# Eight-core LayerNorm, attention and ternary-FFN block on Trainium2: another order and other buffer counts in the first stage (statistics, normalising, transposes, Gram of Wk)

### Which function is being tuned?

```python
xn  = layernorm(x)                                   # no scale, no shift
q, k, v = split(xn @ Wqkv + bqkv, 3)
q   = q / norm(q);  k = k / norm(k)                  # over the 1024 features
kv  = sum over tokens of k * v                       # (4, 1, 1024)
attn = (q * kv) @ Wout + bout
h   = silu((xn @ w1.T) * s1) * ((xn @ w2.T) * s2)    # 4096 wide, ternary weights
h   = gelu((h @ h1.T) * a1);  h = gelu((h @ h2.T) * a2)
out = x + attn + (h @ w3.T) * s3
```

### Which lines change?

Eight x buffers in place of four and six transposed ones in place of four. The first three block rows of the Gram of Wk take their products as each weight tile lands, in banks of their own, and the other five follow; ScalarE takes the first three rows out, VectorE the other five. The loads of the second and third x tile wait for the third and fourth Wk tile. The bias load moves from the start to behind key form 8, the q weights from behind form 4 to behind form 8, the v weights from behind form 10 to behind form 26. In the chunk loop VectorE measures six chunks ahead, ScalarE normalises three ahead and evicts two ahead, TensorE transposes two ahead, each in a loop over single chunks where the loops of ScalarE and VectorE went over pairs.

```diff
 NCH = 32
 ROWLEN = 1028
-LEAD = 2
-NXS = 4
-NXT = 4
+NXS = 8
+NXT = 6
 MSCALE = 0.0625
...
         return 2 * n, 2 * n + 1
-    for i in range(DC):
-        use(("G", 0, i), *range(3 * (i % 2), 3 * (i % 2) + 3))
+    for i, banks in enumerate(((0, 1, 2), (3, 4), (5, 6), (0, 1), (3, 4), (2,), (5,), (7,))):
+        use(("G", 0, i), *banks)
     for g in range(NCH):
         use(("T", 0, g), 6 + g % 2)
...
         xt_ones = at(0, NCH * ROWLEN).rearrange("p (g e) -> p g e", g=NCH)[:, :, D:ROWLEN]
         wk = [at(33024 + kc * 1024, 1024) for kc in range(DC)]
-        xs = [at(33024 + j * 2048, 2048).bitcast(F32) for j in range(NXS)]
-        xT = [at(45856 + j * 1024, 1024) for j in range(NXT)]
+        xs = [at(lo, 2048).bitcast(F32) for lo in (33024, 35072, 37120, 39168, 51456, 53504, 65552, 67600)]
+        xT = [at(lo, 1024) for lo in (45856, 46880, 47904, 48928, 69648, 70672)]
         kt = [at(57344 + u * 2052, 2052) for u in range(4)]
         unread = at(49952, 1026).bitcast(BF16)[:, 0:1025]
...
         s_wk = sem("s_wk")
         s_tp, s_G, s_ev, s_U, s_kq, s_bb = sem("s_tp"), sem("s_G"), sem("s_ev"), sem("s_U"), sem("s_kq"), sem("s_bb")
-        s_diag_u = sem("s_diag_u")
+        s_form = sem("s_form")
         s_fill = sem("s_fill")
         s_w = [sem(f"s_w{j}") for j in range(NR)]
...
             kind, i, n = key
             if kind == "G":
-                return s_U, n + 1
+                return (s_U, n + 1) if n < 3 else (s_form, n - 2)
             if kind == "T":
                 return s_ev, n + 1
...
                 po.dma_start(out=slot(pos), in_=weight_source(*key)).then_inc(s_w[pos % NR], 16)
-            load(("bias", 0, 0))
             for pos, (kind, i, n) in enumerate(RING.items):
                 if kind in ("S1", "sw", "bias"):
                 if (kind, n) in (("q", 0), ("v", 3)):
-                    po.wait_ge(s_mm["k"], 4 if kind == "q" else 10)
+                    po.wait_ge(s_mm["k"], 8 if kind == "q" else 26)
+                if (kind, n) == ("q", 0):
+                    load(("bias", 0, 0))
                 if (kind, i, n) == ("w1", 0, 0):
                     po.wait_ge(s_xt, NCH)
...
             for g in range(NXS):
+                if g in (1, 2):
+                    sp.wait_ge(s_kt[g + 1], 16)
                 load_tokens(g)
                 if g == 0:
...
                     pe.wait_ge(*taken(old))
-            def weights_gram(i):
-
-                room(("G", 0, i))
+            def gram_step(i, e):
+
                 out, width = area(("G", 0, i)), row_width(i)
-                for e in range(DC):
-                    if i == 0 and e % 2 == 0:
-                        pe.wait_ge(s_kt[e // 2], 16)
-                    w = kt[e // 2][:, e % 2 * 1026:e % 2 * 1026 + 1025]
-                    for lo in range(0, width, 512):
-                        hi = min(lo + 512, width)
-                        m = pe.matmul(out[:, lo:hi], w[:, i * 128:(i + 1) * 128], w[:, i * 128 + lo:i * 128 + hi],
-                                      start=(e == 0), stop=(e == DC - 1))
-                m.then_inc(s_G, 1)
+                w = kt[e // 2][:, e % 2 * 1026:e % 2 * 1026 + 1025]
+                for lo in range(0, width, 512):
+                    hi = min(lo + 512, width)
+                    m = pe.matmul(out[:, lo:hi], w[:, i * 128:(i + 1) * 128], w[:, i * 128 + lo:i * 128 + hi],
+                                  start=(e == 0), stop=(e == DC - 1))
+                if e == DC - 1:
+                    m.then_inc(s_G, 1)
+
+            def weights_gram():
+
+                for u in range(4):
+                    pe.wait_ge(s_kt[u], 16)
+                    if u < 3:
+                        for e in (2 * u, 2 * u + 1):
+                            for i in range(3):
+                                gram_step(i, e)
+                for i in range(3):
+                    gram_step(i, 6)
+                    gram_step(i, 7)
+                for i in range(3, DC):
+                    room(("G", 0, i))
+                    for e in range(DC):
+                        gram_step(i, e)
             def transpose_chunk(g):
...
                 pe.wait_ge(s_ev, g + 1)
                 if g < 2:
-                    pe.wait_ge(s_U, DC)
+                    pe.wait_ge(s_U, 3)
+                    pe.wait_ge(s_form, DC - 3)
                 room(("U", 0, g))
                 out = area(("U", 0, g))
...
                     finish(G)
-            for i in range(DC):
-                weights_gram(i)
+            weights_gram()
             pe.wait_ge(s_one, 16)
-            for g in range(LEAD):
-                transpose_chunk(g)
+            transpose_chunk(0)
+            transpose_chunk(1)
             for g in range(NCH):
-                if g + LEAD < NCH:
-                    transpose_chunk(g + LEAD)
+                if g + 2 < NCH:
+                    transpose_chunk(g + 2)
                 key_form(g)
             for s in range(2):
...
                 ac.wait_ge(s_G, i + 1)
-                if i:
-                    ac.wait_ge(s_U, i)
                 src = area(("G", 0, i))
-                ac.activation(mrow[i][:, 0:128], src[:, 0:128], AF.Identity).then_inc(s_diag_u, 1)
+                ac.activation(mrow[i][:, 0:128], src[:, 0:128], AF.Identity)
                 ac.activation(mrow[i][:, 128:row_width(i)], src[:, 128:row_width(i)], AF.Identity,
                               scale=f32(2.0)).then_inc(s_U, 1)
...
                 results(G, 11, bank(1, G), (s_P[2], G + 1))
-            for m in range(LEAD):
-                inverse_deviation(m)
-                normalise(2 * m)
-                normalise(2 * m + 1)
-            for i in range(DC):
+            for i in range(3):
                 take_form(i)
-            for m in range(NCH // 2):
-                ahead = m + LEAD
-                if ahead < NCH // 2:
-                    inverse_deviation(ahead)
-                take_chunk(2 * m)
-                if ahead < NCH // 2:
-                    normalise(2 * ahead)
-                take_chunk(2 * m + 1)
-                if ahead < NCH // 2:
-                    normalise(2 * ahead + 1)
+            inverse_deviation(0)
+            normalise(0)
+            normalise(1)
+            inverse_deviation(1)
+            take_chunk(0)
+            normalise(2)
+            take_chunk(1)
+            for g in range(NCH):
+                if g % 2 == 0 and g // 2 + 2 < NCH // 2:
+                    inverse_deviation(g // 2 + 2)
+                if g + 3 < NCH:
+                    normalise(g + 3)
+                if g + 2 < NCH:
+                    take_chunk(g + 2)
             key_roots()
             ac.wait_ge(s_ini, 16)
...
                 ve.scalar_tensor_tensor(nmr[:, 2 * m:2 * m + 2], mv[:, 4 * m:4 * m + 4:2], -1.0, rstd[:, 2 * m:2 * m + 2],
                                         ALU.mult, ALU.mult).then_inc(s_nmr, 1)
+
+            def take_form(i):
+
+                ve.wait_ge(s_G, i + 1)
+                src = area(("G", 0, i))
+                ve.tensor_copy(mrow[i][:, 0:128], src[:, 0:128])
+                ve.tensor_scalar(mrow[i][:, 128:row_width(i)], src[:, 128:row_width(i)], 2.0, None,
+                                 ALU.mult).then_inc(s_form, 1)
             def square_sum(g):
...
                     rest_21_12(G)
-            for m in range(LEAD):
-                for g in (2 * m, 2 * m + 1):
-                    measure(g)
-                    aggregate(g)
-                shift(m)
             bias = slot(RING.at[("bias", 0, 0)])
-            for m in range(NCH // 2):
-                ahead = m + LEAD
-                if ahead < NCH // 2:
-                    measure(2 * ahead)
-                    measure(2 * ahead + 1)
-                    aggregate(2 * ahead)
-                    aggregate(2 * ahead + 1)
-                square_sum(2 * m)
-                if ahead < NCH // 2:
-                    shift(ahead)
-                square_sum(2 * m + 1)
+            for g in range(2):
+                measure(g)
+                aggregate(g)
+            shift(0)
+            for i in range(3, 6):
+                take_form(i)
+            measure(2)
+            for i in range(6, DC):
+                take_form(i)
+            measure(3)
+            aggregate(2)
+            aggregate(3)
+            shift(1)
+            measure(4)
+            measure(5)
+            aggregate(4)
+            aggregate(5)
+            for g in range(NCH):
+                if g + 6 < NCH:
+                    measure(g + 6)
+                square_sum(g)
+                if g + 6 < NCH:
+                    aggregate(g + 6)
+                if g % 2 == 0 and g // 2 + 2 < NCH // 2:
+                    shift(g // 2 + 2)
             bias_square()
             for j in range(8):
```

### What does the profiler show before the change?

One profiled execution on the slowest core, in us unless ns is written; L12 is line 12 of the kernel. 1 busy time (PEld: TensorE's weight loads), 2 busy tenths in 40 slices (PEclk: granted clock), 3 DMA queues, 4 the chain that ended last, 5 costly groups with the idle time before them and its releaser, 6 DMA issues.

```text
span 2706.9 us, 33930 instructions; the slowest of 8 cores (2679.2 to 2706.9 us)
## 1 busy us (share of the span) xinstructions
PE 2535.6 (94%) x12015; PEld 1164.5 (43%) x12020; DVE 1210.9 (45%) x1528; ACT 558.7 (21%) x811; POOL 197.8 (7%) x378
## 2 busy tenths in 40 slices
PE   5444799999999999999999999999999999999999
PEld 2222445344444444444444444444444444444444
DVE  2222342756763333453333557875333343333354
ACT  2222340333421111111111104541111111111110
POOL 0000000000010000000000000000000000000000
PEclk9666899889999999999999999999999999999999
DMA  5432122566654555455555694455544555555575
GB/s 119 95 78 92 32 48 32 97 129 126 117 94 86 87 92 88 84 86 86 94 87 85 133 183 90 80 93 94 93 82 84 91 89 89 84 85 88 92 135 114
DMA packets 72881, 252.48 MB, mean 93 GB/s; under 512 B 8080, under 2 KB 8336, under 8 KB 72464
## 3 DMA queue, kind: packets, MB, share of 16 engines
q0 software_dynamic: 53712, 195.59, 43.5%
q1 hardware_dynamic: 19008, 54.72, 8.0%
HBM read 426.96 MB, written 18.87 MB: 165 GB/s over the span
## 4 chain that ended last, share of the span: by engine, by line
PE 91%; DVE 3%; issue 3%; ACT 1%; DMA 1%; DVEq 0%; POOL 0%; ACTq 0%; POOLq 0%
PE ps L752 63%; PE ps L625 14%; PE ps L526 4%; PE ps L563 2%; PE ps L734 2%; PE ps L540 2%; PE ps L583 1%; PE ps L508 1%; ACT blk L871 1%; DVE blk L1047 1%; DMA blk<-wkt 1%; DVE blk L1153 1%; PE ps L499 1%; DVE blk L1066 0%; PE ps L605 0%
## 5 line engine op out<-in xcount | busy, mean ns | idle before, releaser
L752 PE MATMUL ps<-blk,ring 128*128 128x512 f16 x8064 | 1742.6, 379 | 7.9 <-DVE tu L1298 3.2
L752 PEld LDWEIGHTS ps<-blk,ring 128*128 128x128 f16 x8064 | 788.4, 98 | 961.4 <-issue 12.1
L625 PE MATMUL ps<-blk,ring 128*128 128x512 f16 x1792 | 411.9, 393 | 2.7 <-DVE tu L1203 2.6
L625 PEld LDWEIGHTS ps<-blk,ring 128*128 128x128 f16 x1792 | 179.9, 101 | 231.3 <-issue 73.6
L389 POOL DMA_DIRECT2D ring<-h_t x256 | 135.1, 528 | 1402.6 <-PE ps L752 1247.3
L1357 DVE TENSOR_TENSOR tb<-ps,ta 128x512 f32<-128x512 f32 x72 | 49.8, 691 | 399.8 <-PE ps L752 399.8
L1367 DVE TENSOR_TENSOR ring<-ring 128x2048 f16<-128x2048 f16 x72 | 88.2, 1225 | 178.1 <-PE ps L752 178.1
L985 ACT ACTIVATE blk<-ps,cst 128x512 f16<-128x512 f32 x64 | 44.0, 687 | 549.6 <-PE ps L752 549.6
L508 PE MATMUL ps<-ones_sb,blk 128*128 128x128 f16 x256 | 30.0, 291 | 130.6 <-ACT blk L871 130.6
L1308 DVE TENSOR_TENSOR tb<-ps,tb 128x512 f32<-128x512 f32 x72 | 49.8, 692 | 188.8 <-PE ps L752 188.6
L1066 DVE SCALAR_TENSOR_TENSOR blk<-ps,blk 128x1025 bf16<-128x1025 f32 x32 | 39.4, 1230 | 203.5 <-PE ps L526 203.5
(11 more groups left out here) (100 smaller groups left out, 1379.1 us busy)
## 6 DMA issues: line engine op xcount, KB each, us to landing
ring<-h_t POOLq DMA_DIRECT2D x256, 512.0 KB, 5.7
ring<-w_t POOLq DMA_DIRECT2D x96, 512.0 KB, 9.3
blk<-x_tm SPq DMA_DIRECT2D x32, 512.0 KB, 4.4
blk<-x_fm SPq DMA_DIRECT2D x16, 512.0 KB, 8.4
part_fm<-blk SPq DMA_DIRECT2D x16, 512.0 KB, 4.8
blk<-part_fm SPq DMA_DIRECT2D x32, 256.0 KB, 19.4
out_fm<-blk SPq DMA_DIRECT2D x32, 256.0 KB, 7.4
ring<-wqkv_t POOLq DMA_DIRECT2D x8, 512.0 KB, 12.0
```

The lines of the kernel that those rows point to most:

```text
L625: m = pe.matmul(out, left, right, start=(k in (1, 2, 5) and c == 0), stop=(c == 3), skip_group_check=k not in (1, 2, 5))
L752: m = pe.matmul(bank(k, G), w[:, kc * 128:(kc + 1) * 128], chunk(OPERAND[layer][k], kc), start=(first and kc == 0), stop=(kc == 15), skip_ ...
```

### How long did it take before?

| | before |
|---|---|
| median of 3 executions | 2709.43 us (2707.88 to 2926.78) |
| profiled execution, its own time | 2708.53 us |
| its span on the slowest core (core 2) | 2706.9 us |
| spans of the eight cores | 2679.2 to 2706.9 us; cores 2 and 3 at 2706.9 and 2705.3, the others at 2679.2 to 2683.5 |
| mean granted TensorE clock | 0.959 and 0.958 on cores 2 and 3, 0.968 or 0.969 on the others |
| TensorE busy over the span | 94% |
| VectorE, ScalarE, GpSimd busy | 45%, 21%, 7% |
| start of the first key form | 45.1 us |
| end of the chain's last key form, start of the first query | 311.3 us, 312.8 us |

### Faster or slower?

Run time went down by 6.4%.

| | before | after |
|---|---|---|
| median | 2709.21 us (4 executions, from 2707.88) | 2535.01 us (4 executions, from 2534.40) |
| ratio | | 0.9356, 95% interval 0.9315 to 0.9396 |
| profiled execution, its own time | 2708.53 us | 2534.40 us |
| its span, slowest core | 2706.9 us (core 2) | 2532.9 us (core 6) |
| cores that keep TensorE's clock | 2679.2 to 2683.5 us | 2505.8 to 2507.1 us |

What follows compares the result with a forecast made beforehand. The prediction took a serial loop across engines, not any engine, to bound the first stage; its end moves from 313 to about 145 us, giving 2709 - 165 = 2544 us. No range was given; other cases were 2580 and about 2700 us.

Steps and rivals of the forecast that it cites:

- No engine was the bound: Old chunk loop, first 313 us: 9.5 us a chunk, VectorE busy about 2.9, ScalarE 2.3, TensorE half the time.
- a two-chunk loop of 3.1 us a chunk: New chunk loop: square sum, shift, normalising, transposes, form, square sum take some 6.2 us for two chunks.
- 2.17 us for a form: TensorE in the chunk loop: time of one key form at full clock, from three in 6.52 us.
- its estimate of 0.6 us for the transposes: TensorE in the chunk loop: estimated transpose time at full clock, beside the time for a form.
- The allowance of 0.3 us for ramp and slow clock: Chunk loop: pace taken as 3.4 us instead of 3.1, making 109 us for 32 chunks.
- TensorE's low clock going: First stage: granted clock 0.67 before; the forecast pace prices TensorE at full clock, with some slow clock allowed.
- the other case: TensorE stays at low clock, about 4.7 us a chunk: stage ends near 185, time 2580 us; no chance given.
- The start: Before the chunk loop: Gram ends near 28 us instead of 42, first form near 33 instead of 45.
- lighter load traffic: Start: weights no longer share the queues with four x tiles and the bias; no size of its own.
- 33 and 109: First form near 33 us and 32 chunks in 109 us, given as stage end at about 145 instead of 313.
- The rest unchanged: After the first stage: TensorE work behind its loads should keep its length.
- one half of the old loop: Old chunk loop: form, square sum, shift, normalising, then the eviction the next form needs, one after another; no separate size.

Runs made afterwards that it cites:

- the first experiment: The changed kernel with ScalarE's chunk loop put back to the old order over pairs, all else as changed: 2655.92 us (one execution).

### Why was the prediction right?

**The main cause.** ScalarE runs its list in order. In the old list each eviction of a transposed chunk stood behind an instruction that waits for VectorE (a normalising, or the inverse deviation of the next pair), and VectorE put the work for these behind the square sum of the last form. So a form could not start before the last form's square sum, and the engines worked one after another: 17.9 us for two chunks. With ScalarE's new list alone in the old kernel the first stage ended at 203.3 us instead of 312.8, and with ScalarE's old list in an otherwise changed kernel at 284.9 instead of 138.5. The Trainium skill says in "Trainium Architecture — The Big Picture", Inside one NeuronCore, that each engine has an instruction stream of its own and that engines meet only through semaphores; the trace agrees, since the eviction at 201.26 us, whose transposes had begun at 182.77 us, stood behind a normalising that waited 6.68 us for VectorE.

**How the 174 us are made up.** In this order of adding the parts, by the time at which the first query started:

| kernel | first query, us | step, us |
|---|---|---|
| before | 312.8 | |
| ScalarE's order | 203.3 | 109.5 |
| and eight x, six transposed buffers | 193.0 | 10.3 |
| and VectorE's order | 150.7 | 42.3 |
| and the start (the whole change) | 138.5 | 12.2 |

Each row is the slowest core of one execution. The eight cores of an execution differ by 2 to 6 us, and by their medians the steps are 112, 7.5, 45 and 11 us, so the size of the two small ones is known to a few us only. The steps hang together. Taking the buffers away from the whole change costs 36.8 us, not 10.3, because statistics six chunks ahead ask for a tile as soon as its buffer is free, and with four x buffers VectorE stood 39.9 us in front of x tiles between 50 and 140 us.

**No engine was the bound.** The prediction said so from busy times (VectorE 2.9 us of 9.5, ScalarE 2.3) and was right: in the whole chunk loop VectorE's busy time is 74.9 us before and 73.0 after, ScalarE's 67.1 in both, and TensorE's was 136.0, while the loop went from 266 to 100 us. In the new loop TensorE, busy for 86.1 of the 100 us, is near to being the bound.

**The pace.** Predicted were a two-chunk loop of 3.1 us a chunk and 3.4 us with ramp and slow clock. Its 2.17 us for a form and its estimate of 0.6 us for the transposes fit the trace (2.31 and 0.61). Measured: 6.27 us for two chunks (from the square sum at 56.87 us to the one at 63.14), on a way that runs through the aggregate and the inverse deviation where the prediction had the shift, and 3.12 us over all 32 ((137.13 - 37.45) / 32). That this loop, and not VectorE's occupancy at almost the same price, sets the pace is shown by a kernel that puts aggregate and shift ahead of the square sum: 2.9 us, the stage 6 to 7 us shorter. The allowance of 0.3 us for ramp and slow clock was too large by 9 us in 32 chunks.

**The clock.** The prediction counted on TensorE's low clock going, without a reason of its own, and priced the other case at 2580 us. It went: in the old loop TensorE was busy half of the time at a mean granted clock of 0.69, a mix of its levels 1.2 and 2.4 GHz, and in the new one 86% at 0.98. For the same matmuls the busy time fell from 136 to 86 us, so of the 166 us that the loop lost 50 us are faster matmuls and 116 us idle time (130 less 14). This clock share was not in the sum as a term of its own. The Trainium skill says in "TensorE: Matmul & The Clock Gate", Part 1, that the throttled state is the default and activity releases it; the two traces agree. No run changes the idle time alone, and its amount does not order the clocks: ScalarE's new list in the old kernel had 55 us idle of 158 at a clock of 0.83, the changed kernel with the old buffers 39 of 135 at 0.90, but the changed kernel with ScalarE's old list 98 of 243 at 0.63, lower than the 0.69 before with 130 of 266.

**The start.** Predicted: the Gram's end near 28 us and the first form near 33. Measured: the last Wk tile landed at 20.2 us instead of 26.6, as the prediction's lighter load traffic has it, though x and the weights go by different queues (SyncE's and GpSimd's), so the queue is not what they shared. The Gram's piece of the chain that ended last ends at 29.6 us (23.99 + 5.62), the first form starts at 37.5, and 45.1 before. This term was mis-sized by 4.5 us: VectorE took Gram rows out ahead of the next statistics, so ScalarE's second inverse deviation waited 5.17 us for its aggregates, with the first eviction and the third normalising behind it; TensorE waited 3.72 us for that normalising, since the third chunk's transposes stand ahead of the first form in its list. Both waits, as core 0 has them in the same execution:

```profile
33.89 0.20 ACT L856 ACTIVATE blk<-blk 128x2 f32<-128x2 f32 x1 [5.17 <-DVE blk L1064]
...
36.77 0.83 PE L523 MATMUL ps<-ones_sb,blk 128*128 128x128 f16 x8 [3.72 <-ACT blk L863]
```

The chain that ended last runs through all of these, but no run takes the statistics first. The late start (4.5 us) and the faster loop (9 us) offset each other in part, and the sum has slips: 33 and 109 make 142 and not 145, and 313 less 145 is 168 and not 165. The stage ended at 138.5 us where 145 was forecast, and the time is 2535 us where 2544 was; that it came so near is in part luck.

**The rest unchanged.** The prediction held that the work behind the stage would keep its length. From the first query to the end it took 2394.1 us before and 2394.4 after.

**What was not seen.** The prediction named one half of the old loop, the normalising behind the shift, and not the other, the inverse deviation behind four statistics and two aggregates (210.64 in the trace before, after a wait of 7.25 us). That half lies in VectorE's order and, by the waits, is most of the 42 us that its new loop brought: with ScalarE's new list and the new buffers in the old kernel ScalarE still waited 71.6 us for aggregates between 44 and 192 us, and 23.3 us between 46 and 150 us once VectorE's order was new too. It was named before the first experiment, but its size showed only when ScalarE's order alone gave 4.95 us a chunk and not the 3.3 to 4 expected.

### What carries over to other kernels?

When every engine of a stage is busy for about half of the time or less, write down the order of each engine's list for two periods of the loop and mark behind which foreign wait each short instruction stands; an eviction that a matmul needs next must not stand behind an instruction that waits for the result of the matmul before. Such a loop costs twice where TensorE falls to its low clock meanwhile (here 116 us of idle time and 50 us of slower matmuls). Deeper buffers come after the order: added to ScalarE's order alone they gave 10 us, and 37 once VectorE's order could use them.

### What did the runs show that was not expected?

More x tiles in flight land later, and hold up the loop little: the median from issue to landing rose from 4.4 to 6.5 us, and to 10.9 us between 60 and 100 us, where five weight and bias tiles were under way too; with eight buffers VectorE waited only 3.1 us for x from 40 to 130 us. But the slack is used up there: the chain that ended last runs through one landing, from the normalising that frees the buffer to the statistics of the new tile.

```profile
79.21 15.36 DMA blk<-x_tm
```
